# A graph attention layer on one core: the first join of a head's sums ahead of the next head's mask, sums dealt out by tile, and a last head that ends in two parts

**Profile.** How to read it: one execution, slowest core, us unless ns; L and a number is a source line. 1 busy time by engine, 2 the same in 40 slices (tenths; PEclk the granted TensorE clock), 3 DMA queues, 4 the chain that set the end, 5 groups by cost and what they waited for, 6 DMA issues and landing times.

```text
span 2743.6 us, 88228 instructions
## 1 busy us (share of the span) xinstructions
PE 2497.9 (91%) x39896; PEld 2350.2 (86%) x39896; DVE 2313.3 (84%) x2219; ACT 2170.0 (79%) x2602; POOL 3.2 (0%) x18
## 2 busy tenths in 40 slices
PE   5999899999989999989999899899899999899996
PEld 2444689999989999989989899899899999899996
DVE  5676788888898888898888898889888888988886
ACT  1289888878778878778888888888788788788884
POOL 0000000000000000000000000000000000000000
PEclk9999999999989999989999999999999999999998
DMA  6588844456564355564356564446553545332110
GB/s 196 176 259 265 280 159 163 134 172 207 167 233 148 134 172 210 166 231 148 134 178 218 177 219 155 151 170 209 187 210 133 172 149 179 126 122 99 69 57 32
DMA packets 261105, 463.93 MB, mean 169 GB/s; under 512 B 14664, under 2 KB 186696, under 8 KB 242248
## 3 DMA queue, kind: packets, MB, share of 16 engines
q1 hardware_dynamic: 260688, 457.55, 49.1%
HBM read 387.71 MB, written 69.80 MB: 167 GB/s over the span
## 4 chain that ended last, share of the span: by engine, by line
PE 70%; ACT 16%; DVE 7%; issue 6%; DMA 1%; SPq 0%; DVEq 0%; ACTq 0%; PEldq 0%
PE ps L1042 62%; ACT shared L463 13%; PE ps L1014 4%; PE ps L950 2%; DVE z L765 1%; DVE shared L721 1%; PE ps L977 1%; DVE stats L802 1%; ACT z L538 1%; DMA z<-in_x_dram 1%; DVE shared L729 1%; ACT z L502 1%; ACT shared L502 1%; PE ps L964 1%; DVE shared L709 0%
## 5 line engine op out<-in xcount | busy, mean ns | idle before, releaser
L1042 PE MATMUL ps<-shared 128*128 128x130 f16 x36864 | 2209.1, 224 | 186.2 <-DVE z L765 172.6
L1042 PEld LDWEIGHTS ps<-shared 128*128 128x128 fp8e4 x36864 | 2182.6, 100 | 194.1 <-issue 194.1
L463 ACT ACTIVATE shared<-s1b,n 128x1024 int8<-128x1024 f32 x864 | 917.1, 1137 | 38.1 <-PE ps L1042 38.1
L463 ACT ACTIVATE shared<-z,n 128x1024 int8<-128x1024 f32 x864 | 915.5, 1137 | 38.6 <-PE ps L1042 38.6
L721 DVE TENSOR_TENSOR shared<-shared,adjt 128x2048 int32<-128x2048 int32 x288 | 659.4, 2290 | 243.9 <-ACT shared L463 243.9
L729 DVE TENSOR_TENSOR shared<-shared,adjt 128x2048 int32<-128x2048 int32 x288 | 658.3, 2286 | 0.0
L459 ACT CAST z<-ps 128x512 int32<-128x512 f32 x120 | 70.1, 584 | 322.0 <-PE ps L950 322.0
L709 DVE TENSOR_SCALAR shared<-s1b,sc 128x1024 int8<-128x1024 f32 x288 | 203.2, 748 | 35.3 <-PE ps L1042 35.3
L709 DVE TENSOR_SCALAR shared<-z,sc 128x1024 int8<-128x1024 f32 x288 | 203.2, 748 | 25.5 <-PE ps L1042 25.4
L617 DVE TENSOR_SCALAR adj_f<-adj_in 128x2048 uint8<-128x2048 int32 x144 | 175.9, 1222 | 14.2 <-PE ps L950 13.3
L1014 PE MATMUL ps<-shared 128*128 128x512 f32 x384 | 168.8, 596 | 0.0
(11 more groups left out here) (98 smaller groups left out, 618.9 us busy)
## 6 DMA issues: line engine op xcount, KB each, us to landing
shared<-v_scratch SPq DMA_DIRECT2D x144, 1040.0 KB, 8.3
adj_in<-in_adj_dram SPq DMA_DIRECT2D x144, 1024.0 KB, 6.7
adjt_scratch<-z SPq DMA_DIRECT2D x120, 256.0 KB, 6.4
adjt<-adjt_scratch SPq DMA_DIRECT2D x30, 1024.0 KB, 8.3
v_scratch<-z SPq DMA_DIRECT2D x12, 1040.0 KB, 6.0
z<-in_x_dram SPq DMA_DIRECT2D x48, 256.0 KB, 2.9
s1b<-negs_scratch SPq DMA_DIRECT2D x24, 512.0 KB, 6.4
z<-negs_scratch SPq DMA_DIRECT2D x24, 512.0 KB, 7.4
```

The costliest lines, as they stand in the source:

```text
L463: return act.activation(cmp_i8[s % 3][:, c * IB:(c + 1) * IB], s1b[n % 2], ACT.Sign, bias=n2[:, h, s * SEG + c:s * SEG + c + 1])
L1042: return pe.matmul(ps[:, r // PER_BANK, at:at + REG], m[:, c * IB + t * P:c * IB + (t + 1) * P], V[hp][:, s * SEG + c, sg], start=first, s ...
```

**Old kernel.**

- median of 3 runs: 2753.17 us (2742.5 to 2759.99)
- profiled execution, its time: 2745.39 us
- its span in the profile: 2743.6 us
- granted TensorE clock, mean: 0.951
- busy: TensorE matmul: 2497.9 us (91%)
- busy: VectorE: 2313.3 us (84%)
- busy: ScalarE: 2170.0 us (79%)
- chain that ended last: PE 70%, ACT 16%, DVE 7%, issue 6%
- largest idle of VectorE: 243.9 us, before the positive mask (L721), until ScalarE's comparisons (L463)

**Computes.**

```python
def gat(x, adj, W, a1, a2):                      # x 6144x512, adj 6144x6144, 8 heads of 64
    h = jnp.einsum('ni,hif->hnf', x, W)
    s1 = jnp.einsum('hnf,hf->hn', h, a1)
    s2 = jnp.einsum('hnf,hf->hn', h, a2)
    scores = leaky_relu(s1[:, :, None] + s2[:, None, :], negative_slope=0.2)
    scores = jnp.where(adj[None] > 0, scores, -9e15)
    att = softmax(scores, axis=-1)
    out = jnp.einsum('hnm,hmf->hnf', att, h)
    return elu(transpose(out, (1, 0, 2)).reshape(6144, 512))

out = layernorm(x + gat(x, adj, W, a1, a2), axis=-1)     # eps 1e-5, no scale or shift
```

**Modification.** In iteration `s == 1` of a head VectorE runs `join(n - 1, 0)` ahead of `take_positive(n, 1)` instead of behind it; `join(n - 1, 1)` stays behind. The 16 sum regions are dealt out as tile by tile (positive and negative sum of one tile side by side) and not as 8 positive and then 8 negative ones, so that banks 0 to 2 hold tiles 0 to 3 whole; segments 0 and 5 therefore wait for both masks at their start, and no longer for the negative one at bank 2. The last head is weighed, divided, added and normalised in two halves of four tiles; in the end six tiles are normalised by ScalarE and two by VectorE, with the test on the inputs' range partly moved into the last head's segment 5.

```diff
@@ weigh: by tile, any part of the tiles
-                r4 = raw[:, 0:NACC].rearrange("p (s t) f -> p s t f", s=2)
-                fac = ac[:, h, :, b * IBT:(b + 1) * IBT].unsqueeze(3).to_broadcast([P, 2, IBT, D1])
+                r4 = raw[:, 2 * t0:2 * t1].rearrange("p (t s) f -> p t s f", s=2)
+                fac = ac[:, h, :, b * IBT + t0:b * IBT + t1].rearrange("p s t -> p t s").unsqueeze(3).to_broadcast(
+                    [P, t1 - t0, 2, D1])
                 dve.wait_ge(evac_a, n + 2)
-                dve.wait_ge(evac_b, n + 2)
+                if t1 == IBT:
+                    dve.wait_ge(evac_b, n + 2)
...
@@ VectorE, loop over heads and segments
                     if n or s >= MADE - 1:
+                        if s == 1 and n:
+                            join(n - 1, 0)
                         if n or s >= MADE:
                             take_positive(n, s)
                         if s == 1 and n:
-                            join(n - 1, 0)
                             join(n - 1, 1)
...
@@ VectorE, last head
             join(n, 0)
+            weigh(n, 0, cut[0], cut[1])
+            divide(n, 0, cut[0], cut[1])
+            add_elu(n, 0, cut[0], cut[1])
             join(n, 1)
-            weigh(n)
-            divide(n)
...
-            add_elu(n)
-            statistics(NB - 1, range(IBT))
-            normalise(NB - 1, range(IBT))
+            weigh(n, 1, cut[1], cut[2])
+            divide(n, 1, cut[1], cut[2])
+            statistics(NB - 1, range(cut[0], cut[1]))
+            add_elu(n, 1, cut[1], cut[2])
+            shifts(0)
+            statistics(NB - 1, range(cut[1], cut[2]), 1)
+            judge()
+            shifts(1)
...
@@ TensorE
                     def accumulate(c, r, first):
-                        sg, t = r // IBT, r % IBT
+                        sg, t = r % 2, r // 2
...
                     if s in (0, NSEG - 1):
+                        pe.wait_ge(neg_done, q + 1)
+                        pe.sem_inc(passed_pe, 1)
                         for bank in range(6):
-                            if bank == 2:
-                                pe.wait_ge(neg_done, q + 1)
-                                pe.sem_inc(passed_pe, 1)
                             if s == 0 and bank == 3:
                                 pe.wait_ge(evac_b, n + 1)
                                 pe.sem_inc(passed_pe, 1)
```

More of the change, by code:

```diff
@@ L29 @@
 DVE_TILES = (6, 7)
+HALVES = (slice(0, 4), slice(4, 8))
+LAST_ACT = ((0, 1, 2, 3), (4, 5))
+LAST_DVE = ((), (6, 7))
 MADE = 3
@@ L160, in bass_gat @@
         rstd = sb("rstd", [P, IBT], F32)
+        shift = sb("shift", [P, IBT], F32)
         epsc = sb("epsc", [P, 1], F32)
         wn = sb("wn", [P, 1], F32)
-        judged = sb("judged", [P, 4], F32)
+        judged = sb("judged", [P, 8], F32)
         bad = sb("bad", [P, 1], F32)
@@ L242, in bass_gat @@
         y_normed = sem("y_normed")
+        y_normed_act = sem("y_normed_act")
+        y_shift = sem("y_shift")
         out_stored = sem("out_stored")
@@ L413, in _ @@
                         load_y(b)
-            for t in range(NT - IBT, NT):
-                sp.wait_ge(y_normed, t + 1)
-                sp.dma_start(out_r[t], y[:, t % IBT]).then_inc(out_stored, 16)
+            by_act = by_dve = 0
+            for k in range(2):
+                for t in range(HALVES[k].start, HALVES[k].stop):
+                    if t in LAST_ACT[k]:
+                        by_act += 1
+                        sp.wait_ge(y_normed_act, by_act)
+                    else:
+                        by_dve += 1
+                        sp.wait_ge(y_normed, NT - IBT + by_dve)
+                    sp.dma_start(out_r[NT - IBT + t], y[:, t]).then_inc(out_stored, 16)
             sp.wait_ge(out_stored, 16 * NT)
@@ L539, in low_parts, with negative_part, root, normalise @@
                                ).then_inc(low_b if half else low_a, 1)
-            def negative_part(n):
-                act.wait_ge(val_made, n + 1)
+            def negative_part(n, part=0, tiles=slice(0, IBT)):
+                act.wait_ge(val_made, n + part + 1)
                 if n:
                     act.wait_ge(y_added, n)
[L545 to L551, removed]
+                act.activation(ex[:, tiles], val[:, tiles], ACT.Relu, scale=-1.0).then_inc(neg_part, 1)
+                act.wait_ge(neg_part, n + part + 1)
+                act.activation(ex[:, tiles], ex[:, tiles], ACT.Exp, scale=-1.0).then_inc(ex_made, 1)
+            def root(b, part=0, tiles=slice(0, IBT)):
+                act.wait_ge(y_aggr, b * IBT + tiles.stop)
+                act.activation(std[:, tiles], mvs[:, tiles, 1], ACT.Sqrt, bias=epsc[:, 0:1]).then_inc(y_std, 1)
+            def normalise(part, tiles):
+                act.wait_ge(y_shift, part + 1)
+                for t in tiles:
+                    act.activation(y[:, t, :], y[:, t, :], ACT.Identity, bias=shift[:, t:t + 1],
+                                   scale=rstd[:, t:t + 1]).then_inc(y_normed_act, 1)
             act.wait_ge(lo_made, 2 * NT)
@@ L579, in _ @@
             low_parts(NHEADS - 1, 0)
+            negative_part(NHEADS - 1, 0, HALVES[0])
             low_parts(NHEADS - 1, 1)
-            negative_part(NHEADS - 1)
-            root(NB - 1)
+            negative_part(NHEADS - 1, 1, HALVES[1])
+            for k in range(2):
+                root(NB - 1, k, HALVES[k])
+                normalise(k, LAST_ACT[k])
             def path():
@@ L765, in join, with weigh @@
                 dve.tensor_tensor(dst, banks[:, :, :, 0:D1], dst, ALU.add).then_inc(evac_b if half else evac_a, 1)
-            def weigh(n):
+            def weigh(n, part=0, t0=0, t1=IBT):
                 b, h = n // NH, n % NH
-                r4 = raw[:, 0:NACC].rearrange("p (s t) f -> p s t f", s=2)
-                fac = ac[:, h, :, b * IBT:(b + 1) * IBT].unsqueeze(3).to_broadcast([P, 2, IBT, D1])
+                r4 = raw[:, 2 * t0:2 * t1].rearrange("p (t s) f -> p t s f", s=2)
+                fac = ac[:, h, :, b * IBT + t0:b * IBT + t1].rearrange("p s t -> p t s").unsqueeze(3).to_broadcast(
+                    [P, t1 - t0, 2, D1])
@@ L771, in weigh @@
                 dve.wait_ge(evac_a, n + 2)
-                dve.wait_ge(evac_b, n + 2)
+                if t1 == IBT:
+                    dve.wait_ge(evac_b, n + 2)
                 dve.wait_ge(ac_ready, 1)
                 dve.tensor_tensor(r4, r4, fac, ALU.mult).then_inc(scaled, 1)
-                dve.wait_ge(scaled, n + 1)
-                dve.tensor_tensor(num, r4[:, 0], r4[:, 1], ALU.add).then_inc(added, 1)
-            def divide(n):
+                dve.wait_ge(scaled, n + part + 1)
+                dve.tensor_tensor(num[:, t0:t1], r4[:, :, 0], r4[:, :, 1], ALU.add).then_inc(added, 1)
@@ L779, in divide @@
+            def divide(n, part=0, t0=0, t1=IBT):
                 b, h = n // NH, n % NH
[L780 to L785, removed]
+                dve.wait_ge(added, n + part + 1)
+                dve.reciprocal(rec[:, t0:t1], num[:, t0:t1, D]).then_inc(rec_made, 1)
+                dve.tensor_scalar(okt[:, h, b * IBT + t0:b * IBT + t1], num[:, t0:t1, D], VSCALE * LEAST, None,
+                                  ALU.is_ge).then_inc(ok_made, 1)
+                dve.wait_ge(rec_made, n + part + 1)
+                dve.tensor_tensor(val[:, t0:t1], num[:, t0:t1, 0:D],
+                                  rec[:, t0:t1].unsqueeze(2).to_broadcast([P, t1 - t0, D]), ALU.mult
@@ L786, in divide, with add_elu @@
                                   ).then_inc(val_made, 1)
-            def add_elu(n):
+            def add_elu(n, part=0, t0=0, t1=IBT):
                 b, h = n // NH, n % NH
-                yh = y[:, :, h * D:(h + 1) * D]
+                yh = y[:, t0:t1, h * D:(h + 1) * D]
                 if h == 0:
                     dve.wait_ge(y_loaded, (b + 1) * IBT * 16)
[L793 to L797, removed]
@@ L799, in statistics @@
-            def statistics(b, tiles):
-                dve.wait_ge(y_added, (b + 1) * NH)
+                dve.wait_ge(val_made, n + part + 1)
+                dve.scalar_tensor_tensor(yh, val[:, t0:t1], 0.0, yh, ALU.max, ALU.add).then_inc(y_half, 1)
+                dve.wait_ge(ex_made, n + part + 1)
+                dve.wait_ge(y_half, n + part + 1)
+                dve.scalar_tensor_tensor(yh, ex[:, t0:t1], -1.0, yh, ALU.add, ALU.add).then_inc(y_added, 1)
+            def statistics(b, tiles, part=0):
+                dve.wait_ge(y_added, (b + 1) * NH + part)
@@ L814, in normalise, with judge_early @@
                                       ALU.subtract, ALU.mult).then_inc(y_normed, 1)
+            def judge_early():
+                dve.wait_ge(ok_made, NHEADS - 1)
+                dve.tensor_reduce(judged[:, 0:1], okt[:, 0:NH - 1, :].rearrange("p h t -> p (h t)"), AX.X, ALU.min
+                                  ).then_inc(judge_step, 1)
+                dve.tensor_reduce(judged[:, 1:2], okt[:, NH - 1, 0:NT - IBT], AX.X, ALU.min).then_inc(judge_step, 1)
```

(30 more changed lines are left out.)

**Effect.** Change in run time: -4.1%.

The changed kernel takes 2636.19 us (median, 2632.88 to 2639.51), the kernel before in the same comparison 2747.84 us (2740.66 to 2759.99): a ratio of 0.9589 with a 95% interval of 0.9547 to 0.9632. That is faster, by 112 us, but slower than the range forecast, 2505 to 2615 us.

A forecast was written before the change was run, and what follows sets the result against it. TensorE was taken to bound the loop over heads. Waits 172.6, clock 66 and end 5, less 55 us left over, gave 189 us, so about 2560 us; expected 2555 us, between 2505 and 2615 us.

The forecast's parts named there:

- should vanish: At changes of heads: with the first join ahead of the positive mask, TensorE's usual wait goes, 172.6 us in all.
- 35 us of VectorE being late: At the next block's first two heads, statistics and normalisation delay VectorE: 7 us of waits left in each of five blocks.
- the clock: After each change of heads, the first 82 matmuls run slow, 1.4 us a change: about 66 us to win.
- the end: After the last head: its two halves overlap, saving an estimated 5 us of the end's 22.
- The second join: Behind the mask, done about 1324.3 us; TensorE needs some 4.1 us for banks 0 to 2, so no wait.
- the 20 us left for slow clock: At the next block's first two heads: 4 us of slow clock left in each of five blocks.
- should be met early: Start of segments 0 and 5: the new wait for both masks was expected to be met early; no cost given.
- the strongest way to a loss: VectorE falls behind; the negative-mask wait in two segments of every head adds 264 us: about 2828 us; slower 0.02.

**Why the forecast gain came only in part.**

The forecast was 2555 us, with a gain of 189 us by its sum; measured were 2636.19 us, a gain of 112 us.

**Main cause.** The forecast said that, with the first join ahead of the positive mask, the usual wait of TensorE at a change of heads "should vanish" at the 47 changes, but for 35 us of VectorE being late. The wait for the join did: 172.6 us before, 19.6 us after. But at 22 of the changes TensorE jumps back to the start of its two-head loop, and there it now stands for 3.1 to 4.1 us although the sums are joined, 76.8 us in all, and mostly runs the next segment at a lower clock: 9.10 us in place of 7.50 at the turn looked at. The forecast had no term for this. Before the change the stop lay under a join wait of about the same length, 3.26 us, and could not be seen. With the loop body of the changed kernel made four and eight heads long, 12 and 18 of the 22 jumps went, and the stretch of the heads shrank by 54.2 and 84.4 us, 4.5 to 4.7 us a jump; the times were 2587.17 and 2550.09 us. The same edit (eight heads) in the kernel before left its time as it was (ratio 0.9988, 0.9964 to 1.0013). The 76.8 us of stops are as large as the missing 77 us, and that is partly luck: the other terms were off as well, and nearly cancel. The waits for the join were 15 us less than the 35 us allowed, while a new wait for masks took 9.7 us, the clock gave 4.5 us less and the end 1.9 us less than forecast.

That a jump back makes TensorE fetch its program again fits the queue that loads instructions: it moved 362 packets with 22 jumps, 338 with 10 and 326 with 4, two packets a jump. The Trainium skill, page "Runtime: NRT & Kernel Launch", section "Instruction fetch mechanics", says that prefetch is purely sequential and that a taken branch out of the window forces a fetch of the target before execution goes on. The stops of 3.37 and 3.46 us at two turns agree, and so does the 0.19 us at a change that the longer body freed of its turn. The moment when such a fetch ends stands in none of the traces; the tie to the turn is shown, while the fetch as its inner cause is argued from the packets.

**What was right.** The join was the wait that counted, and moving it brings the whole gain: the kernel before with that one line moved took 2621.93 us. The second join, still behind the mask, did not become a wait of its own at the ordinary changes. VectorE is late at one change of heads in a block, where statistics and normalisation fall: five waits of about 4 us, 19.6 us in all, where the forecast had left 35 us.

**The clock.** The forecast counted 66 us of slow matmuls to be won and left 20 us of it: 46 us. Measured: 41.5 us (2209.1 to 2167.6 us busy). The size was right by chance. With eight heads in the loop body, and so 18 turns fewer, the busy time fell to 2141.3 us, 67.8 us below before: the turns kept 26 us of the gain, and the 20 us left for slow clock had been meant for the late joins at the block's change.

**The wait for both masks.** At the start of segments 0 and 5 TensorE now waits for both masks, and the forecast said that this "should be met early"; it cost 9.7 us in 21 waits, about 0.45 us each. That is small beside the 264 us that the forecast named as the strongest way to a loss, which did not come about, but it takes back more than the 3.1 us that the two-part end gave (forecast: 5 us).

**The step that failed** is thus the one from "the join arrives in time" to "the wait is gone": the 172.6 us were counted as won, while the turn of TensorE's loop, which ends at the same place at 22 of the 47 changes, was put at nothing and cost 76.8 us of stops. A wait shows the last thing that was waited for; what ended just before it, or is only slightly shorter, is hidden. The code before had the hint: a loop over two heads in TensorE's program. The trace of the kernel before had one too. Behind a join wait that ended at 1324.41 us, at a turn, 82 matmuls ran, and then there was a short gap that no semaphore explains:

```profile
1330.79 2.77 PE L1042 MATMUL ps<-shared 128*128 128x130 f16 x46 [0.28 <-issue]
```

The trace has six such gaps of 0.15 to 1.0 us, all of them at turns.

**What to carry to other kernels.**

Before a wait is counted as won, look for what else ends at the same place: the turn of an engine's own loop is a candidate whenever the wait falls on the loop's edge, and lengthening the body is a cheap test for it. If a stop comes at every second change and the program loops over two, or moves to every fourth when the body is four long, it is the turn. Put a loop's turn where the engine has to wait anyhow, or make the body so long that few turns are left.

**What the runs showed of the hardware that was not expected.**

A jump back in TensorE's program costs a stop of 3.1 to 4.1 us where nothing else is waited for (22 turns, 3.5 us on average). Taking the jumps out by a longer loop body gave back 4.5 to 4.7 us each, the low clock behind the stop included; two packets of the instruction queue go with each jump (5.93 MB in 362 packets is 16.4 KB each). The granted clock was 0.52 in the 3 us after a stop of 3.46 us, and 1.00 in the segment before it. And a releaser that the profile names for such a stop can be a bystander: with the join moved alone 54.4 us, 17 waits that all stand at turns, are put down to positive masks, and the one looked at was of segment 1, which the waiting segment 0 does not need.
